# Nine TensorE passes over a cleared tile, ahead of the first loads' arrival, are left out

### What does this kernel compute?

```python
x = x + 0.5 * ffn(layernorm(x))          # W_r, W_k, W_v, mu_r, mu_k
x = x + linear_attention(layernorm(x))   # with gated retrieval of segment states
x = x + 0.5 * ffn(layernorm(x))
x = x + 0.5 * routed_attention(layernorm(x))   # 50 routing iterations, local and heavy attention
x = x + latent_attention(layernorm(x))
x = x + 0.5 * routed_attention(layernorm(x))

def ffn(x):
    x_prev = concatenate([zeros, x[:, :-1]], axis=1)
    xr = mu_r * x + (1 - mu_r) * x_prev
    xk = mu_k * x + (1 - mu_k) * x_prev
    return sigmoid(xr @ W_r.T) * (square(relu(xk @ W_k.T)) @ W_v.T)
```

### Which lines change?

The nine passes that TensorE issues after `blank` is cleared and before it waits for x are left out; the wait for `blank` stays, and all passes in `turn_y` stay.

```diff
--- before.py
+++ after.py
@@ -1528,7 +1528,6 @@
         @block.tensor
         def _(pe):
             pe.wait_ge(*marked["blank"])
-            pulse(pe, bank[7], 9)
             pe.wait_ge(x_loaded, 16)
             pe.wait_ge(consts_loaded, 16)
             ffn_tensor(pe, F[0], 4, 1)
```

### What did one profiled run look like?

One profiled execution on the slowest core, in us unless ns is written; L12 is line 12 of the kernel. 1 busy time (PEld: TensorE's weight loads), 2 busy tenths in 40 slices (PEclk: granted clock), 3 DMA queues, 4 the chain that ended last, 5 costly groups with the idle time before them and its releaser, 6 DMA issues.

```text
span 177.0 us, 3952 instructions; the slowest of 8 cores (176.0 to 177.0 us)
## 1 busy us (share of the span) xinstructions
PE 163.7 (93%) x1569; PEld 97.7 (55%) x1573; DVE 114.7 (65%) x403; ACT 74.8 (42%) x189; POOL 27.6 (16%) x69
## 2 busy tenths in 40 slices
PE   7979899998999999989897999989999999998983
PEld 2455647572757546738544355555375654673851
DVE  0354699537999899962552855311799989996252
ACT  2381840183634445424506355271353444542360
POOL 8203402104001020016011000000400102000600
PEclk9999999999999999999999999999999999999999
DMA  5998100000000000000000000000000000000001
GB/s 142 205 329 306 58 0 6 0 0 4 2 0 4 0 6 0 4 0 0 0 0 6 0 0 0 4 0 0 4 2 0 4 0 0 4 2 4 0 2 30
DMA packets 1427, 4.97 MB, mean 28 GB/s; under 512 B 128, under 2 KB 896, under 8 KB 1280
## 3 DMA queue, kind: packets, MB, share of 16 engines
q1 hardware_dynamic: 1264, 4.52, 8.7%
q10 hardware_dynamic: 144, 0.20, 0.6%
HBM read 4.59 MB, written 0.13 MB: 27 GB/s over the span
## 4 chain that ended last, share of the span: by engine, by line
PE 46%; DVE 36%; DMA 6%; issue 5%; ACT 3%; POOL 2%; SPq 1%; DVEq 0%; ACTq 0%
DVE r_part L1169 20%; PE bank L272 11%; DMA w_sb<-w_dram 6%; PE bank L1344 4%; PE bank L1319 3%; DVE g_mx L1127 3%; PE bank L1361 2%; PE bank L744 2%; DVE g_oT L1134 2%; DVE a_mx L1470 1%; PE bank L911 1%; PE bank L895 1%; DVE h_p L1216 1%; PE bank L757 1%; PE bank L391 1%
## 5 line engine op out<-in xcount | busy, mean ns | idle before, releaser
L272 PE MATMUL bank<-blank 128*128 128x512 bf16 x175 | 49.3, 397 | 3.5 <-DVE blank L1514 1.0
L1169 DVE SCALAR_TENSOR_TENSOR r_part<-r_e,r_level,c_sb 2x256 f32<-2x256 f32 x94 | 44.4, 472 | 3.0
L272 PEld LDWEIGHTS bank<-blank 128*128 128x128 bf16 x175 | 15.8, 102 | 22.9 <-issue 5.2
L1470 DVE TENSOR_REDUCE a_mx<-bank 128x2 f32<-128x512 f32 x16 | 10.3, 686 | 5.9 <-PE bank L1319 5.9
L1413 ACT ACTIVATE wide<-bank 128x512 f32<-128x512 f32 x16 | 8.9, 597 | 6.3 <-PE bank L1348 6.3
L264 POOL TENSOR_TENSOR roots<-rs_v,minus_half 128x2 f32<-128x2 f32 x6 | 4.3, 711 | 42.4 <-DVE rs_v L238 28.1
L1319 PE MATMUL bank<-a_km,l_a 64*128 64x512 f32 x32 | 9.6, 623 | 0.5 <-DVE a_km L1466 0.5
L1344 PE MATMUL bank<-l_a,a_km 64*128 64x256 f32 x64 | 9.5, 389 | 0.5 <-ACT a_mT L1407 0.5
L290 ACT ACTIVATE yT<-bank 128x256 f32<-128x256 f32 x6 | 2.3, 385 | 15.1 <-PE bank L285 11.8
L988 ACT ACTIVATE g_p<-bank 128x768 f32<-128x768 f32 x8 | 6.5, 810 | 5.0 <-PE bank L750 5.0
L717 PE MATMUL bank<-g_zT,w_sb 128*128 128x256 f32 x32 | 7.4, 386 | 0.6 <-ACT g_zT L1018 0.6
(11 more groups left out here) (299 smaller groups left out, 304.4 us busy)
## 6 DMA issues: line engine op xcount, KB each, us to landing
w_sb<-w_dram SPq DMA_DIRECT2D x1, 2374.5 KB, 16.7
c_sb<-c_dram SPq DMA_DIRECT2D x1, 948.0 KB, 9.0
w_sb<-w_dram SPq DMA_DIRECT2D x1, 385.0 KB, 17.2
w_sb<-w_dram SPq DMA_DIRECT2D x1, 384.5 KB, 10.4
w_sb<-w_dram ACTq DMA_DIRECT2D x1, 193.0 KB, 3.2
x<-x_dram SPq DMA_DIRECT2D x1, 128.0 KB, 3.4
out_dram<-x SPq DMA_DIRECT2D x1, 128.0 KB, 2.0
c_sb<-c_dram SPq DMA_DIRECT2D x1, 65.0 KB, 3.1
```

Source lines behind the costliest of these rows:

```text
L272: pe.matmul(to[:, :], blank[:], blank[:].unsqueeze(1).to_broadcast([P, 4, P]), start=True, stop=True)
L1169: ins = dve.scalar_tensor_tensor(r_part[:], r_e[:, 0:T], level, c("share", ROUTES).to_broadcast([ROUTES, T]), ALU.min, ALU.mult, accum_out ...
L1470: dve.tensor_reduce(a_mx[:, r, h, g, :], bank[SCORES_IN[i % len(SCORES_IN)]].rearrange("p (s k) -> p s k", s=2), AX_X, ALU.max, negate=Tru ...
```

### What were the times without the change?

| | |
|---|---|
| time, median of 2 runs | 178.58 us (178.53 to 178.63) |
| profiled execution: its own time, span of the slowest core | 178.79 us, 177.0 us |
| spans of the 8 cores | 176.0 to 177.0 us |
| granted TensorE clock, mean of each core | 0.999 to 1.0 |
| busy: PE, DVE, ACT, POOL | 93%, 65%, 42%, 16% of the span |
| passes over `blank` (L272), whole kernel | x175, 49.3 us busy |
| of these before the first transposes (core 0) | x21, from 0.98 us, 7.14 us |
| chain that ended last, largest engines | PE 46%, DVE 36%, DMA 6% |

### What did the forecast say?

Until the linear attention stage the kernel was taken to wait for loads, with a dependent chain behind and the slowest core setting the time. 178.6 + 1.8 + 0.5 - 0.4 = 180.5 us, lowered to 180.3 us; range 178.7 to 182.2 us.

### What happened to the run time?

The kernel now needs 1.1% more time.

The changed kernel takes 180.64 us (median) against 178.59 us for the kernel before, measured side by side: a ratio of 1.0107 with a 95% interval of 1.008 to 1.0135, so it is slower, by 1.4 to 2.4 us. The profiled execution took 180.01 us (before: 178.79 us), and its slowest core spans 178.2 us (before: 177.0 us).

A forecast was written before the change was run, and what follows sets the result against it.

The forecast's parts named there:

- The nine passes free nothing on the path: Kernel start: TensorE would only idle until x lands at about 4.4 us, so removing the passes frees no time by itself.
- Their worth is the clock, not a first use: Kernel start: the nine passes raise TensorE's clock; pass spacing goes from 0.43 us (1.2 GHz) to 0.20 us (2.4 GHz).
- The twelve passes take 5.1 us at 1.2 GHz and the transposes start at 9.5 us, 1.8 us late: Behind x: 12 x 0.43 = 5.1 us if the clock stays low; transposes at 9.5 us, not 7.74.
- Some cores carry the slow clock into the real matmuls, 0.3 to 0.8 us more: Feed-forward stage: some cores keep the slow clock into its matmuls, costing 0.3 to 0.8 us more; the slowest sets the time.
- the 0.5 us of the sum: Feed-forward matmuls: the sum adds 0.5 us; slow clock there on some cores was put at 0.3 to 0.8 us.
- About 0.37 us of the shift is hidden by the wait for the next stage's weights: Next stage: its 14 passes wait for weights until 12.60 us, hiding about 0.37 us up to the transposes.
- Everything behind is a chain that doesn't recover the loss: Behind the next stage's transposes: one dependent chain with warm clock, which does not recover the remaining shift.
- The clock might rise as early in the twelve passes as before, and the time stay at 178.5 us: Twelve passes behind x: clock rises about as early as before, shift under the slack, 178.5 us; no separate chance given.
- A clock that stays low through the feed-forward stage costs some 4 us: Feed-forward stage, the slower case: clock stays low throughout, costing some 4 us (182.6 us); no separate chance given.
- 1.8 + 0.5 - 0.4 = 1.9 us: Terms added to 178.6 us: 1.8 late transposes, 0.5 slow clock in feed-forward matmuls, less 0.4 slack before the next transposes.
- The last step, from 180.5 down to 180.3 us: End of the sum: 180.5 us lowered to 180.3 us because the clock rises earlier on some cores.

### Why was the prediction right, and where its terms were off?

The main cause: the nine passes ran while the loads were on their way and brought the clock from 1.2 to 2.4 GHz before the twelve passes that stand behind the loads, or within the first five of these (passes 0.43 us apart up to 6.50 us on the latest core, then 0.21 us). Without the nine these twelve start at 1.2 GHz from an idle engine (5.08 us for the twelve on core 3, not 2.88 us), and since they stand ahead of the transposes in TensorE's queue, the first feed-forward stage starts late: at 8.5 to 9.6 us over the cores, not 6.9 to 8.1 us. Leaving out eight of the twelve passes as well brought the time from 180.64 to 178.90 us. Moving the nine behind the loads, so that all 21 ran behind them, brought it to 182.48 us. The Trainium skill, TensorE: Matmul & The Clock Gate, section "What's actually happening", has low as the default state of TensorE's clock and activity as what releases it. The traces agree, with 0.43 us a pass at first and 0.21 us later.

- *The nine passes free nothing on the path.* Right. On core 3 they had filled 4.02 us ahead of the loads' arrival; without them TensorE idled for 4.98 us until the constants were in, and nothing started earlier.
- *Their worth is the clock, not a first use.* Right. With the nine passes kept, but at 128 columns each and so over by 2.12 us, the time was 180.21 us, close to the changed kernel's.
- *The twelve passes take 5.1 us at 1.2 GHz and the transposes start at 9.5 us, 1.8 us late.* The mechanism held, and the slowest core measured 5.08 us and 9.63 us. As a size for all cores it was too large: the clock rose within the twelve on most of them, and the transposes came 0.4 to 2.5 us later, core by core. From slowest to slowest core it was 8.07 to 9.63 us, 1.56 us. The forecast compared with core 0 (7.74 us), which wasn't the latest of before.
- *Some cores carry the slow clock into the real matmuls, 0.3 to 0.8 us more.* Not seen in the profiled execution of the changed kernel, whose feed-forward matmuls ran at 2.4 GHz on all cores. With the nine passes at 128 columns one core showed it, at 0.45 us, and it was the slowest. So the 0.5 us of the sum wasn't measured in the changed kernel.
- *About 0.37 us of the shift is hidden by the wait for the next stage's weights.* Right in kind for core 0, and too small there. The forecast counted from 15.05 us, when both halves of y are ready, to the transposes at 15.42 us. The transposes need only the first half at first: on core 3 of the changed kernel they start 0.40 us after y is begun (16.38 and 16.78 us). Without the wait the second transposes come 7.1 us after the first; core 0 of the kernel before had 7.74 to 15.42 us, so its slack was 15.42 - 7.74 - 7.1 = 0.58 us. Five of the eight cores had no such slack: on core 3 the second transposes moved from 14.92 to 16.78 us, 1.86 us, and the first 1.81 us. From slowest core to slowest core they moved from 15.42 to 16.78 us, 1.36 us.
- *Everything behind is a chain that doesn't recover the loss.* Right: from the second transposes to the end, 161.4 to 161.6 us on the slowest core of the kernel before, the changed one and five others run to test this.
- *The clock might rise as early in the twelve passes as before, and the time stay at 178.5 us.* It didn't: the earliest rise was at 7.65 us, and before it was at 6.50 us on the latest core.
- *A clock that stays low through the feed-forward stage costs some 4 us.* It didn't stay low in the changed kernel. With eight of the twelve passes left out as well it did for nearly the whole stage, and the stage took 1.4 us more.

That 180.3 us was forecast and 180.64 us measured is in part luck. The terms of the sum, 1.8 + 0.5 - 0.4 = 1.9 us, compare with 1.56 us, none seen, and a slack of 0.58 us on one core and none on five. The last step, from 180.5 down to 180.3 us for cores whose clock rises earlier, went the wrong way.

The profiled execution shows 1.2 us of loss, the medians 2.05 us. The slowest core of the other executions of the changed kernel spans 178.3 to 179.6 us, median 178.8 us, where the profiled one has 178.2 us; for the kernel before the median is 176.8 us. So the profiled execution of the changed kernel is one of its faster ones, and the cause of the remaining 0.8 us stays open. It may be slow clock in real matmuls, as in the 0.45 us above. It may also be constants that land later on some core: the twelve passes began at 4.98 us on core 3, but at 5.35 us on a core of the kernel with eight of them. Twelve slow passes from there would put the transposes at 5.35 + 4.65 = 10.0 us by estimate, with the 4.65 us that core 3 took (9.63 - 4.98), 0.4 us later than core 3. In the kernel before fast passes absorb such a delay, as on its core 3, where they began at 5.31 us. Neither was seen in a trace of the changed kernel.

### What carries over to other kernels?

Passes that only keep TensorE's clock up were free here while TensorE waited for a load, and became a delay once they stood in the queue ahead of work whose input was ready. Count them in time at 1.2 GHz, not at 2.4: the same twelve passes of 512 columns took 2.88 us on core 3 of the kernel before and 5.08 us on core 3 of the changed one. So early passes and the count behind the load have to be set together. The metric is the slowest of eight cores, and the moment of the rise differs between them, so compare slowest with slowest over all cores, not one core with itself.

### What was not expected of the hardware?

- The moment of the rise differs from core to core under the same program. With the passes of the changed kernel starting at 4.45 to 4.95 us it came from 7.65 us on one core to 9.6 us on another, 2.9 to 4.7 us after the first pass; in the kernel before, with the first pass at 0.98 us, core 5 ran fast at 4.46 us and core 1 not before 6.5 us.
- The granted clock on the page reads 1.00 while the first passes run at half speed, though a fall later in a kernel (the one of the next point) was recorded as 0.50. The spacing of the weight loads tells both. The Trainium skill, TensorE: Matmul & The Clock Gate, section "Seeing it yourself", says that the recorded clock events are not fully to be trusted; here that holds for the start of the kernel.
- The clock can fall behind a gap not much longer than one that the kernel before has (1.84 us, and there 0.97 us between matmuls on core 0): with the nine passes kept and those behind the loads cut to four, one core of eight waited 1.84 us for the second stage's weights, ran on fast for about half a microsecond and then dropped to 1.2 GHz, and lost what had been won. Another core waited 1.77 us in the same execution and kept its clock.
